# A vision-tower kernel's front part reordered: split terms on GpSimd, exponents released apart, sines first, and half of a tile's normalisation on ScalarE

## The chip, the cores and the metric

The kernel runs on the 8 cores of one Trainium2 chip, each with its own share of the batch and no exchange between them. Time is the device time of the slowest core in microseconds, the median of several executions. PE is TensorE (matmuls; PEld is its weight load), DVE is VectorE, ACT is ScalarE, POOL is GpSimd, and SP (SyncE) issues most DMAs.

## The reference

The computation is one layer of a tower on 32 x 64 tokens of width 1024. First the tokens themselves are generated from complex poles (this is the stage that the change touches); then a normalisation, two kinds of attention on the same projections, a residual, a second normalisation and a gated low-rank layer.

```python
def tokens(A_abslog, A_phase, C, L=1024):      # A: 64 x 64 poles
    dtA = log(exp(A_abslog + 1j * A_phase))
    Cc = (C[..., 0] + 1j * C[..., 1]) * (A - 1.0) / dtA
    K = exp(dtA[:, :, None] * arange(L))       # pole, position
    return 2.0 * einsum('chn,hnl->chl', Cc, K).real

h = tokens(...)
h = h + attention(layernorm(h), Wq, Wk, Wv, Wo)
h = h + ffn(layernorm(h), gate_w, base_w, base_b, lora_A, lora_B)
```

## The kernel before, in words

A core has 4 sequences of 64 tokens, so 256 tokens in two tiles of 128. Every engine has one stream of instructions written out by hand in `build`, and semaphores tie the streams together; what stands first in a stream runs first.

**Tokens stage.** A position l is split as 64·a + b (a coarse, b fine; in the code `COARSE` is 16 and `FINE` 64). The coarse factors are made directly on VectorE and ScalarE from `params` (log magnitude `la`, phase `u`). The fine ones come from TensorE: `params` is split into three bf16 terms (`terms`, lines 398 to 403, on VectorE), these are transposed (L253), copied back (L408, `terms_copied`) and multiplied by a constant matrix `outer` that a DMA brings in (`outer_in`). Four matmuls of 512 columns (L258) give the fine phases, four more (`exponent(q)`, L261) the fine exponents, one for each of four chunks q of poles. The exponents of chunks 0 and 1 are repeated, `UNREAD` = 24 matmuls in all, and only the last releases ScalarE (`logs`); the repetitions are not read. ScalarE takes the exponentials (`decays`, L311), sines and cosines (`trig_fine`, L329 to L334).

For each chunk VectorE forms the real coarse factor `gre` (`real`, L370 to L378, semaphore `g_re`), multiplies the fine cosines by their magnitudes (`cosines`, L383, `fine_re`), and for chunks 2 and 3 adds up the imaginary factor (`imaginary_sum`, L388 and L391, `g_im`) from a product that GpSimd has made (`imaginary`, L238 to L241, `g_pool`). GpSimd also multiplies the fine sines by their magnitudes (`sines`, L246, `fine_im`). TensorE then sums over the poles in 64x64 fp32 products (`products`, L284): each group of 32 matmul records is one `products(q, i)`; chunks 0 and 1 have three groups, chunks 2 and 3 two. Between two groups stand 6 unread exponents (`BETWEEN`), which wait for all decays.

**Norm stage.** The tokens are copied out, transposed to rows (L481), and their statistics taken (L497 to L506, once for each tile). `normalise` (VectorE, L514) normalises the two halves of tile 0, `normalise_act` (ScalarE, L518 to L524) those of tile 1. TensorE transposes them back (L536, four for each half of a tile, in the order half 0 of tile 0, half 0 of tile 1, half 1 of tile 0, half 1 of tile 1), ScalarE rounds them to fp16 (`high`, L549, `x_high`), VectorE keeps the rest (`low`, L554, `x_low`). The first matmuls of the attention (L791 to L793) wait for half 0 of both tiles.

**Weights.** SP loads the first group of attention weights in four transfers of 768 KB right after `params`, `x` and `ident`; GpSimd splits them (L635) after the tokens stage. The next eight transfers wait for the last product of the tokens stage.

## Time and profile before

| | us |
|---|---|
| median of 3 runs | 314.96 (314.8 to 316.01) |
| the profiled execution, its own time | 314.54 |
| its span, slowest core (core 2) | 312.8 |
| spans of all cores | 311.7 to 312.8 |
| PE busy | 296.8 (95%) |
| DVE busy | 242.0 (77%) |
| ACT busy | 188.7 (60%) |
| POOL busy | 77.1 (25%) |

The span is what the profiler sees from the first to the last instruction of a core; the execution's own time has 1.7 us more around it. The granted TensorE clock is 1.00 on every core. Busy shares are averages over stages: whether an engine's work costs time is read from the chain of waits.

### The profile page before, as it was taken

Reading aid. Unit: us, or ns where it says so; the run is one execution under the profiler, and the core shown is the slowest. Engines: PE = TensorE matmul, PEld = TensorE weight load, DVE = VectorE, ACT = ScalarE, POOL = GpSimd, SP = SyncE. Lnnn points to the kernel's source line nnn. Section 1 sums busy time; section 2 is a strip of 40 time slices with the busy share of each in tenths; the row PEclk is TensorE's granted clock in tenths of the full one; section 3 lists DMA queues with packets and bytes.
Section 4 is the critical chain, followed back from the end, with each engine's and each line's share of the span. In section 5 each row is a group of like instructions: output and inputs, shape, how many; then the busy total and the mean of one; then the engine's idle time right before and its main releaser. Section 6 shows DMA issues by size and latency. Waiting matters only on the chain.

```text
span 312.8 us, 6157 instructions; the slowest of 8 cores (311.7 to 312.8 us)
## 1 busy us (share of the span) xinstructions
PE 296.8 (95%) x2164; PEld 172.5 (55%) x2164; DVE 242.0 (77%) x439; ACT 188.7 (60%) x584; POOL 77.1 (25%) x75
## 2 busy tenths in 40 slices
PE   0987799999999999999999999999999999999995
PEld 0367674764764855855756656655454444445542
DVE  5897786899899899899899899747564999656331
ACT  6986654579879979889889889856522000021100
POOL 0699910184212231240200000073030000001130
PEclk9999999999999999999999999999999999999999
DMA  5920899997616607606616500699919980000003
GB/s 130 310 74 5 218 304 350 273 339 220 192 68 180 220 6 202 203 1 201 203 13 203 189 3 1 193 296 358 328 56 313 310 291 12 0 0 2 0 2 134
DMA packets 10367, 50.09 MB, mean 160 GB/s; under 512 B 1536, under 2 KB 2176, under 8 KB 8288
## 3 DMA queue, kind: packets, MB, share of 16 engines
q1 hardware_dynamic: 10080, 49.29, 50.6%
q10 hardware_dynamic: 256, 0.40, 0.6%
q8 instruction: 18, 0.29, 0.4%
q14 instruction: 13, 0.11, 0.1%
HBM read 48.64 MB, written 1.05 MB: 159 GB/s over the span
## 4 chain that ended last, share of the span: by engine, by line
PE 85%; DVE 6%; ACT 3%; DMA 2%; POOL 2%; issue 1%; ACTq 0%; DVEq 0%; POOLq 0%
PE bank L1143 18%; PE bank L791 13%; PE bank L792 12%; PE bank L793 12%; PE bank L904 3%; PE bank L887 3%; PE bank L1179 2%; PE bank L1178 2%; PE bank L1180 2%; PE bank L261 2%; PE bank L841 2%; PE bank L843 2%; DMA base_parts<-in_outer 2%; PE bank L284 2%; PE bank L885 2%; DVE group L651 1%
## 5 line engine op out<-in xcount | busy, mean ns | idle before, releaser
L791 PE MATMUL bank<-group,x_high 128*128 128x256 bf16 (+1 forms) x256 | 84.0, 328 | 1.0 <-DVE x_low L554 1.0
L792 PE MATMUL bank<-group,x_high 128*128 128x256 f16 (+1 forms) x256 | 83.8, 327 | 0.0
L793 PE MATMUL bank<-group,x_low 128*128 128x256 bf16 (+1 forms) x256 | 83.8, 327 | 0.0
L651 DVE TENSOR_TENSOR group<-group 128x1536 f16<-128x1536 f32 x24 | 42.6, 1775 | 0.0
L705 POOL TENSOR_TENSOR base_parts<-base_parts 128x512 f16<-128x512 f32 x16 | 22.6, 1437 | 59.8 <-DVE work L1065 59.8
L791 PEld LDWEIGHTS bank<-group,x_high 128*128 128x128 f16 x256 | 24.9, 97 | 21.7 <-issue 8.2
L657 ACT ACTIVATE group<-group 128x1536 bf16<-128x1536 bf16 x24 | 35.3, 1495 | 0.0
L793 PEld LDWEIGHTS bank<-group,x_low 128*128 128x128 f16 x256 | 24.9, 97 | 17.2
L1143 PE MATMUL bank<-group,oT 128*128 128x512 bf16 (+1 forms) x144 | 33.3, 387 | 0.0
L792 PEld LDWEIGHTS bank<-group,x_high 128*128 128x128 f16 x256 | 24.9, 97 | 13.7
L705 POOL TENSOR_TENSOR group<-group 128x512 f16<-128x512 f32 x12 | 12.3, 1052 | 67.5 <-DMA group<-in_wo 52.0
L1143 PE MATMUL bank<-base_parts,oT 128*128 128x512 bf16 x112 | 26.8, 388 | 0.0
L922 ACT ACTIVATE work<-bank,work 128x128 f32<-128x128 f32 x64 | 22.7, 373 | 2.7 <-issue 1.4
L1143 PEld LDWEIGHTS bank<-group,oT 128*128 128x128 bf16 x144 | 13.7, 96 | 18.3 <-issue 0.3
L937 ACT ACTIVATE work<-bank,work 128x64 f32<-128x64 f32 x64 | 19.4, 330 | 5.6 <-DVE work L1036 5.5
L1196 ACT ACTIVATE work<-work,eps 128x1 f32<-128x1 f32 x2 | 0.6, 294 | 36.5 <-DVE work L1227 36.5
L971 ACT ACTIVATE work<-bank 128x512 f16<-128x512 f32 (+1 forms) x32 | 17.4, 595 | 6.5 <-PE bank L843 6.5
L1238 POOL TENSOR_TENSOR h_rows<-h_rows,bias 128x1024 f32<-128x1024 f32 x2 | 4.8, 2394 | 65.4 <-DVE work L1279 65.4
L930 ACT ACTIVATE work<-work 128x128 f32<-128x128 f32 x64 | 20.7, 423 | 0.2 <-DVE work L1022 0.2
L1143 PEld LDWEIGHTS bank<-base_parts,oT 128*128 128x128 bf16 x112 | 10.4, 96 | 14.2 <-issue 1.4
L635 DVE TENSOR_TENSOR group<-group 128x1024 f16<-128x1024 f32 (+1 forms) x12 | 18.0, 1642 | 0.0
L986 ACT ACTIVATE oT<-bank 128x256 bf16<-128x256 f32 x32 | 10.8, 402 | 11.4 <-PE bank L904 11.4
(198 smaller groups left out, 577.1 us busy)
## 6 DMA issues: line engine op xcount, KB each, us to landing
group<-in_wqkv SPq DMA_DIRECT2D x32, 768.0 KB, 6.2
group<-in_wo SPq DMA_DIRECT2D x9, 1024.0 KB, 13.0
base_parts<-in_wo SPq DMA_DIRECT2D x7, 1024.0 KB, 26.5
group<-in_base SPq DMA_DIRECT2D x8, 512.0 KB, 7.7
out_rows<-h_rows SPq DMA_DIRECT2D x4, 256.0 KB, 2.0
ag<-in_ag SPq DMA_DIRECT2D x1, 544.0 KB, 24.2
bias<-in_base_b SPq DMA_DIRECT2D x1, 512.0 KB, 23.0
lb<-in_lb SPq DMA_DIRECT2D x1, 512.0 KB, 25.4
```

Of the source, the lines that this page charges most:

```text
L635: last = engine.tensor_tensor(rest, part, high, ALU.subtract)
L651: nc.vector.tensor_tensor(packed(g, i)[1], words, halves(words)[0], ALU.subtract).then_inc(w_ready, 1)
L657: nc.scalar.activation(packed(g, i)[0], halves(words)[0], ACT.Copy).then_inc(w_high, 1)
L705: last = engine.tensor_tensor(rest, part, high, ALU.subtract)
L791: mm(out, xh[:, c, tok], wv[0], start=(c == first), stop=False, skip_group_check=True)
L792: mm(out, xh[:, c, tok], wv[1], start=False, stop=False, skip_group_check=True)
L793: last = mm(out, xl[:, c, tok], wv[0], start=False, stop=(c == KC - 1), skip_group_check=True)
L922: last = a(E[:, p, h, :], QP[p][:, h * DH:(h + 1) * DH], ACT.Exp, bias=qnb[:, p, h:h + 1], accum_out=qsum[:, p, h:h + 1])
L930: last = a(E[:, p, h, :], E[:, p, h, :], ACT.Copy, scale=qrs[:, p, h:h + 1])
L937: last = a(Es[:, p, j, :], SC[:, j, :], ACT.Exp, bias=snb[:, p, j:j + 1], accum_out=ssum[:, p, j:j + 1])
L971: a(dst.rearrange("p b h t -> p h b t"), src[:].rearrange("p h (b t) -> p h b t", b=2), ACT.Copy).then_inc(qt_copied, 1)
L1143: last = nc.tensor.matmul(Y[t][y][:], m.oT[:, t, head, :], w, start=(head == 0 and part == 0), stop=(head == HEADS - 1 and part == 1))
```

## The change

Seven edits, all ahead of the attention.

1. The three terms are made by GpSimd (`split`), four operations one after the other, each waiting for the last; VectorE goes straight on to the coarse phases and copies the transposed terms only after three small operations that stood behind the copy.
2. SP waits for `outer` to land (`arranged`) before it issues the first weights.
3. The unread exponents: 16 of chunk 1, then that of chunk 0, which releases the first decay alone; then 12 of chunk 1, the last of which releases the second. That makes 29 in place of 24.
4. GpSimd does the sines of chunk 1 before the imaginary product of chunk 2.
5. VectorE does the sum of a chunk (L391) behind the first product of the next chunk (`real_first`) instead of directly behind its own product.
6. VectorE normalises half 0 of tile 0 and both halves of tile 1; ScalarE half 1 of tile 0.
7. ScalarE computes that half's shift between the two tiles' roots.

```diff
 APART = 2
-UNREAD = 24
...
+    def arranged(sp):
+        sp.wait_ge(outer_in, 16)
...
         nc.gpsimd.affine_select(m.identb[:], m.identb[:], [[1, P]], ALU.is_equal, 0.0, base=0, channel_multiplier=-1).then_inc(m.identb_made, 1)
+
+    def split(pool):
+
+        g = nc.gpsimd
+        pool.wait_ge(link, 1)
+        g.tensor_copy(terms[:, :, 0, :], params).then_inc(pool_link, 1)
+        pool.wait_ge(pool_link, 2)
+        g.tensor_tensor(rest, params, terms[:, :, 0, :], ALU.subtract).then_inc(pool_link, 1)
+        pool.wait_ge(pool_link, 3)
+        g.tensor_copy(terms[:, :, 1, :], rest).then_inc(pool_link, 1)
+        pool.wait_ge(pool_link, 4)
...
-        pool.wait_ge(pool_link, 2)
...
+        pool.wait_ge(pool_link, 5)
...
-        for i in range(UNREAD):
-            last = exponent(i % 2)
-        last.then_inc(logs, 2)
+        for i in range(UNREAD[0]):
+            exponent(1)
+        exponent(0).then_inc(logs, 1)
+        for i in range(UNREAD[1]):
+            last = exponent(1)
...
-        def real(q):
+        def real_first(q):
             positive(dve, g_re, q)
             v.tensor_tensor(q1, outer_of(0, q), inner(pre_psum, q), ALU.mult)
+
+        def real(q):
+
             if q == 0:
                 dve.wait_ge(fine_turns, 3)
...
-        def imaginary_sum(q):
+        def imaginary_second(q):
             dve.wait_ge(g_re, q + 1)
             dve.wait_ge(fine_re, q + 1)
-            after(done(v.tensor_tensor(q4_psum, outer_of(1, q), inner(pre_psum, q), ALU.mult)))
+            return done(v.tensor_tensor(q4_psum, outer_of(1, q), inner(pre_psum, q), ALU.mult))
+
+        def imaginary_sum(q, second):
+            after(second)
             dve.wait_ge(g_pool, q + 1)
...
-        after(done(v.tensor_copy(terms[:, :, 0, :], params)))
-        after(done(v.tensor_tensor(rest, params, terms[:, :, 0, :], ALU.subtract)))
-        c = done(v.tensor_copy(terms[:, :, 1, :], rest))
-        w1 = done(v.tensor_tensor(t1, u.unsqueeze(2).broadcast_to([P, HJ, MC]), mc, ALU.mult))
-        after(c)
-        v.tensor_tensor(terms[:, :, 2, :], rest, terms[:, :, 1, :], ALU.subtract).then_inc(terms_ready, 1)
-        after(w1)
+        after(done(v.tensor_tensor(t1, u.unsqueeze(2).broadcast_to([P, HJ, MC]), mc, ALU.mult)))
         after(done(v.tensor_scalar(c1, t1, MAGIC, None, ALU.add)))
         v.scalar_tensor_tensor(flat(t1), flat(c1), MAGIC, flat(t1), ALU.subtract, ALU.subtract).then_inc(coarse_turns, 1)
-        dve.wait_ge(terms_t, 1)
-        v.tensor_copy(factors_t[0:KT], terms_psum).then_inc(terms_copied, 1)
         dve.wait_ge(coarse_turns, 1)
         v.tensor_scalar(w, t1[:, :, COARSE], -2 * PI, None, ALU.mult)
         c = done(v.tensor_tensor(den, la, la, ALU.mult))
         after(c)
         v.tensor_tensor(den2, w, w, ALU.mult)
+        dve.wait_ge(terms_t, 1)
+        v.tensor_copy(factors_t[0:KT], terms_psum).then_inc(terms_copied, 1)
         dve.wait_ge(dec_done, 1)
         dve.wait_ge(coarse_trig, 1)
...
         for q in range(CHUNKS):
+            real_first(q)
+            if second is not None:
+                imaginary_sum(q - 1, second)
             real(q)
             if q == 0:
                 reduced(3)
             cosines(q)
-            if q >= APART:
-                imaginary_sum(q)
-
-    return dict(multipliers=multipliers, sync=sync, summed=summed, unit=unit, powers=powers, inputs=inputs,
+            second = imaginary_second(q) if q >= APART else None
+        imaginary_sum(CHUNKS - 1, second)
+
+    return dict(multipliers=multipliers, sync=sync, arranged=arranged, summed=summed, unit=unit, split=split, powers=powers, inputs=inputs,
...
     PER = HALF // FINE
+    BY_DVE = [(0, 0), (1, 0), (1, 1)]
...
-        v = nc.vector
-        dve.wait_ge(rs_ready, 1)
-        dve.wait_ge(var_ready, 1)
-        for j in range(2):
-            v.tensor_scalar(xn[:, 0, half(j)], R[0][j][:], mv[:, 0, 0:1], rs[:, 0, :], ALU.subtract, ALU.mult).then_inc(xn_ready[0], 1)
+        for t, j in BY_DVE:
+            dve.wait_ge(rs_ready, t + 1)
+            dve.wait_ge(var_ready, t + 1)
+            nc.vector.tensor_scalar(xn[:, t, half(j)], R[t][j][:], mv[:, t, 0:1], rs[:, t, :], ALU.subtract, ALU.mult).then_inc(xn_dve, 1)
+
+    def shifted(act):
+
+        nc.scalar.activation(shift[:, 0:1], mv[:, 0, 0:1], ACT.Copy, scale=-1.0).then_inc(negated, 1)
+        act.wait_ge(negated, 1)
+        act.wait_ge(rs_ready, 1)
+        nc.scalar.activation(shift[:, 1:2], shift[:, 0:1], ACT.Copy, scale=rs[:, 0, :]).then_inc(shift_ready, 1)
     def normalise_act(act):
-
-        nc.scalar.activation(shift[:, 0:1], mv[:, 1, 0:1], ACT.Copy, scale=-1.0).then_inc(negated, 1)
-        act.wait_ge(negated, 1)
-        act.wait_ge(rs_ready, 2)
-        nc.scalar.activation(shift[:, 1:2], shift[:, 0:1], ACT.Copy, scale=rs[:, 1, :]).then_inc(shift_ready, 1)
         act.wait_ge(shift_ready, 1)
-        for j in range(2):
-            nc.scalar.activation(xn[:, 1, half(j)], R[1][j][:], ACT.Identity, bias=shift[:, 1:2], scale=rs[:, 1, :]).then_inc(xn_ready[1], 1)
+        nc.scalar.activation(xn[:, 0, half(1)], R[0][1][:], ACT.Identity, bias=shift[:, 1:2], scale=rs[:, 0, :]).then_inc(xn_act, 1)
     def unread(pe):
...
             for t in range(TILES):
-                pe.wait_ge(xn_ready[t], j + 1)
+                if (t, j) in BY_DVE:
+                    pe.wait_ge(xn_dve, BY_DVE.index((t, j)) + 1)
+                else:
+                    pe.wait_ge(xn_act, 1)
...
             sp.dma_start(m.ident[:], io["ident"]).then_inc(m.ident_in, 16)
+            tok["arranged"](sp)
             for piece in LOADS[:PAIRS]:
...
         def _(pool):
             tok["unit"](pool)
+            tok["split"](pool)
             tok["inputs"](pool)
             tok["powers"](pool)
             tok["imaginary"](pool, 0)
             tok["sines"](pool, 0)
             tok["imaginary"](pool, 1)
+            tok["sines"](pool, 1)
             tok["imaginary"](pool, 2)
-            tok["sines"](pool, 1)
             tok["sines"](pool, 2)
             tok["imaginary"](pool, 3)
             tok["sines"](pool, 3)
...
                     tok["copy"](act, q, 1)
-            for t in range(TILES):
-                norm["root"](act, t)
+            norm["root"](act, 0)
+            norm["shifted"](act)
+            norm["root"](act, 1)
```

VectorE at the start of the program, rows of before (lines 394 to 413: scaling of the phase, coarse exponents, the terms, coarse phases, the copy of the transposed terms, three small operations):

```order
L394 TENSOR_SCALAR work<-work 128x32
L396 TENSOR_TENSOR work<-work 128x544
L398 CAST work<-work 128x2x32
L399 TENSOR_TENSOR work<-work 128x64
L400 CAST work<-work 128x2x32
L401 TENSOR_TENSOR work<-work 128x544
L403 TENSOR_TENSOR work<-work 128x2x32
L405 TENSOR_SCALAR work<-work 128x544
L406 SCALAR_TENSOR_TENSOR work<-work 128x544
L408 COPY work<-bank 96x256
L410 TENSOR_SCALAR work<-work 128x32
L411 TENSOR_TENSOR work<-work 128x32
```

and of the changed kernel (L420 is L396, L422 to L424 are L401 to L406, L431 is the copy):

```order
L418 TENSOR_SCALAR work<-work 128x32
L420 TENSOR_TENSOR work<-work 128x544
L422 TENSOR_TENSOR work<-work 128x544
L423 TENSOR_SCALAR work<-work 128x544
L424 SCALAR_TENSOR_TENSOR work<-work 128x544
L426 TENSOR_SCALAR work<-work 128x32
L427 TENSOR_TENSOR work<-work 128x32
L429 TENSOR_TENSOR work<-work 128x32
L431 COPY work<-bank 96x256
L435 TENSOR_TENSOR work<-work 128x32
```

The four operations on terms have left; the copy has moved from before to behind the three operations of 32 columns.

GpSimd in the tokens stage, from the imaginary product of chunk 0 on (L238 and L239, or L241 alone for chunks 2 and 3, are `imaginary`; L246 is `sines`), before:

```order
L238 TENSOR_TENSOR base_parts<-base_parts,work 128x512
L239 TENSOR_TENSOR base_parts<-base_parts,work 128x512
L246 TENSOR_TENSOR work<-work 128x512
L238 TENSOR_TENSOR base_parts<-base_parts,work 128x512
L239 TENSOR_TENSOR base_parts<-base_parts,work 128x512
L241 TENSOR_TENSOR base_parts<-base_parts,work 128x512
L246 TENSOR_TENSOR work<-work 128x512 x2
L241 TENSOR_TENSOR base_parts<-base_parts,work 128x512
L246 TENSOR_TENSOR work<-work 128x512
```

and changed (L253, L254 and L256 for `imaginary`, L261 for `sines`):

```order
L253 TENSOR_TENSOR base_parts<-base_parts,work 128x512
L254 TENSOR_TENSOR base_parts<-base_parts,work 128x512
L261 TENSOR_TENSOR work<-work 128x512
L253 TENSOR_TENSOR base_parts<-base_parts,work 128x512
L254 TENSOR_TENSOR base_parts<-base_parts,work 128x512
L261 TENSOR_TENSOR work<-work 128x512
L256 TENSOR_TENSOR base_parts<-base_parts,work 128x512
L261 TENSOR_TENSOR work<-work 128x512
L256 TENSOR_TENSOR base_parts<-base_parts,work 128x512
L261 TENSOR_TENSOR work<-work 128x512
```

The sines of chunk 1 have moved ahead of the imaginary product of chunk 2; the operations are the same.

VectorE at the end of the tokens stage, before, from the cosines of chunk 2 (L383) to the sum of chunk 3:

```order
L383 TENSOR_TENSOR work<-bank,work 128x512
L388 TENSOR_TENSOR bank<-base_parts,bank 128x512
L391 TENSOR_TENSOR base_parts<-base_parts,bank 128x512
L370 TENSOR_TENSOR base_parts<-base_parts,bank 128x512
L376 TENSOR_TENSOR bank<-base_parts,bank 128x512
L378 TENSOR_TENSOR base_parts<-base_parts,bank 128x512
L383 TENSOR_TENSOR work<-bank,work 128x512
L388 TENSOR_TENSOR bank<-base_parts,bank 128x512
L391 TENSOR_TENSOR base_parts<-base_parts,bank 128x512
```

The changed kernel has the same nine operations; the sum of chunk 2 (L391) has moved behind L370, the first product of chunk 3.

ScalarE in the norm stage, before (roots L504 and L506, shift L518 and L521, normalisation L524), and then changed:

```order
L504 ACTIVATE n_sd<-n_mv,eps 128x1
L506 ACTIVATE n_rs<-n_sd 128x1
L504 ACTIVATE n_sd<-n_mv,eps 128x1
L506 ACTIVATE n_rs<-n_sd 128x1
L518 ACTIVATE n_shift<-n_mv 128x1
L521 ACTIVATE n_shift<-n_shift,n_rs 128x1
L524 ACTIVATE base_parts<-bank,n_shift,n_rs 128x512 x2
L549 ACTIVATE x_high<-bank 128x16x32 x4
```

```order
L527 ACTIVATE n_sd<-n_mv,eps 128x1
L529 ACTIVATE n_rs<-n_sd 128x1
L540 ACTIVATE n_shift<-n_mv 128x1
L543 ACTIVATE n_shift<-n_shift,n_rs 128x1
L527 ACTIVATE n_sd<-n_mv,eps 128x1
L529 ACTIVATE n_rs<-n_sd 128x1
L547 ACTIVATE base_parts<-bank,n_shift,n_rs 128x512
L575 ACTIVATE x_high<-bank 128x16x32 x4
```

One of the two normalisations of 512 columns has left ScalarE, and the shift stands between the roots.

## Rows read from the trace of the kernel before

**Rows 1.** Chain of waits up to the attention: start us, us, what

```profile
1.24 6.37 DMA base_parts<-in_outer
...
7.75 1.86 PE bank L258 x4
9.61 6.95 PE bank L261 x24
...
16.59 2.18 ACT work L311 x4
...
20.04 1.03 POOL base_parts L238
```

**Rows 2.** Timeline, 3 to 8 us: start, us, engine line op, form, idle before

```profile
3.07 0.73 DVE L396 TENSOR_TENSOR work<-work 128x544 f32<-128x544 f32 x1 [0.18 <-DMA work<-in_mult]
...
4.51 1.28 ACT L1449 ACT_TABLE_LOAD   x1
...
6.19 0.28 DVE L408 COPY work<-bank 96x256 bf16<-96x256 bf16 x1
6.31 0.66 ACT L316 ACTIVATE work<-work 128x544 f32<-128x544 f32 x1 [0.52 <-DVE work L406]
...
6.70 0.20 DVE L413 TENSOR_TENSOR work<-work 128x32 f32<-128x32 f32 x1
```

**Rows 3.** Groups by line: count, busy us, mean ns, idle before

```profile
L230 POOL TENSOR_TENSOR base_parts<-base_parts 128x128 f32<-128x128 f32 x1 | 1.0, 1016 | 0.1
...
L226 POOL TENSOR_TENSOR base_parts<-work 128x128 f32<-128x128 f32 x2 | 0.8, 414 | 9.2 <-DVE work L429 9.2
```

**Rows 4.** The same for VectorE, first 40 us

```profile
L434 DVE TENSOR_TENSOR bank<-work 128x512 f32<-128x512 f32 x1 | 1.0, 953 | 0.0
...
L433 DVE TENSOR_TENSOR bank<-work 128x512 f32<-128x512 f32 x1 | 0.7, 693 | 0.0
```

**Rows 5.** Timeline, 14.5 to 31 us, the four computing engines

```profile
14.53 1.28 ACT L1456 ACT_TABLE_LOAD   x1
...
17.29 0.69 DVE L383 TENSOR_TENSOR work<-bank,work 128x512 f32<-128x512 f32 x1 [0.57 <-ACT work L311]
...
23.09 2.50 POOL L246 TENSOR_TENSOR work<-work 128x512 f32<-128x512 f32 x2
...
24.42 5.82 PE L284 MATMUL bank<-base_parts,work 64*64 64x64 f32 x192 [0.80 <-POOL work L246]
...
25.07 0.69 DVE L376 TENSOR_TENSOR bank<-base_parts,bank 128x512 f32<-128x512 f32 x1
...
27.91 0.69 DVE L391 TENSOR_TENSOR base_parts<-base_parts,bank 128x512 f32<-128x512 f32 x1
```

**Rows 6.** Timeline, unread exponents of TensorE in the stretch from 14.66 us

```profile
14.44 1.89 PE L261 MATMUL bank<-base_parts,work 96*128 96x512 bf16 x8
```

**Rows 7.** Timeline of the norm stage

```profile
34.60 1.49 DVE L514 TENSOR_SCALAR base_parts<-bank,n_mv,n_rs 128x512 f32<-128x512 f32 x2
...
35.05 0.20 ACT L506 ACTIVATE n_rs<-n_sd 128x1 f32<-128x1 f32 x1
...
35.42 0.66 PE L536 MATMUL bank<-ident,base_parts 128*128 128x128 f32 x4 [0.55 <-DVE base_parts L514]
...
36.53 1.53 PE L536 MATMUL bank<-ident,base_parts 128*128 128x128 f32 x12 [0.45 <-ACT base_parts L524]
...
37.04 2.05 ACT L549 ACTIVATE x_high<-bank 128x512 f16<-128x512 f32 x4
```

**Rows 8.** Timeline, from the rest of the split inputs on

```profile
37.67 2.48 DVE L554 TENSOR_TENSOR x_low<-bank,x_high 128x512 f16<-128x512 f32 x4 [1.58 <-ACT x_high L549]
...
39.10 0.28 PE L791 MATMUL bank<-group,x_high 128*128 128x256 bf16 x1 [1.04 <-DVE x_low L554]
```

**Rows 9.** Stretches of core 2: PE, PEld, DVE, ACT, POOL busy, clock, DMA

```profile
39.00:312.00 273.00, 269.46 (x1742) 153.62 (x1742) 212.90 (x371) 159.63 (x537) 48.23 (x40) 1.00 0.52 162
```

**Rows 10.** GpSimd's split of the first weights

```profile
27.80 12.03 POOL L635 TENSOR_TENSOR group<-group 128x512 f16<-128x512 f32 x12
```

8 lines of the change are left out of this document (6 added, 2 removed).

## The prediction

> **What bounds the kernel now.** I read the chain of waits first [rows 1]. The reader should see that it changes engines often up to 39 us and hardly at all after. The stretches say why: from 39 us on TensorE is busy 269.5 of 273.0 us at a granted clock of 1.00 [rows 9], so nothing the change does can be lost or gained there except by the attention's start, at 39.10 [rows 8]. The change is worth what it takes off that start, and every time below is one of its stations. In order they are: the landing of `outer` at 7.61 (1.24 + 6.37), four phase matmuls from 7.75, 24 unread exponents to 16.56, four decays from 16.59 [rows 1], GpSimd's products to 24.34, TensorE's last 192 products from 24.42 to 30.24 [rows 5], and then the norm stage to 39.10.
>
> I then read the timeline of the other engines for what stands close behind each of those waits, because a wait that is removed only exposes the next. Three are close. VectorE's last sum (L391) starts at 27.91 and ends at 28.60, while TensorE's last group of 32 products starts about 5.82 / 192 x 32 = 0.97 before its end, at 29.27 [rows 5]: only 0.7 us to spare. ScalarE is through with its table load at 15.81 (14.53 + 1.28) [rows 5] and waits for the exponents until 16.59. And the phase matmuls' other input, the copied terms, is there at 6.47 [rows 2], 1.1 us before `outer`.
>
> **Terms on GpSimd, the copy moved, `outer` alone.** VectorE loses four operations of about 0.2 us each (one on 32 columns takes 0.20 [rows 2]). They overlap a little; I put 0.6 us on what they cost the coarse phases, which ScalarE waits for at 6.31 [rows 2]. Call D the time by which that wait ends sooner. It has a floor on ScalarE: its table load runs to 5.79 [rows 2], so D is at most 6.31 - 5.82 = 0.49. Its other bound is interference. GpSimd's subtraction of 128 columns took 1016 ns while VectorE worked on two operands of `work`, against 414 ns for a product of the same size before [rows 3], and VectorE's second such operation took 953 ns against 693 for the first [rows 4]: 0.26 us for one GpSimd operation. The four new operations have 64 columns and run beside four VectorE operations of that kind (L396 is one, 0.73 us [rows 2]). At half of 0.26 each they take 0.52 back, at the whole 1.04. So D lies between -0.4 and 0.49; the half is the nearest in size and gives 0.08, and since some will fall into gaps I take 0.15.
>
> The Trainium skill (SBUF — State Buffer, section "SBUF: two separate sides") says that VectorE with two SBUF inputs and GpSimd exclude each other for a whole instruction, whoever comes first. The rows agree in kind. By that rule each of the four would hold VectorE for its full length, about 0.2 us, so D would be 0.6 - 0.8 = -0.2 and the sum 0.35 us smaller.
>
> The copy now comes behind the operation that starts at 6.70: 6.70 + 0.10 to start, 0.28 to copy [rows 2], 0.14 to TensorE (7.61 to 7.75 [rows 1]), so the phase matmuls start at 7.2 - D = 7.05, if the terms and `outer` are there. GpSimd's four operations begin near 2.95. At 0.4 each they end at 4.6, at 1.0 each at 7.0. The first is covered; the second would put the start at about 8. Now `outer` shares the transfer engines with four weight transfers; after the change it has only `params`, `x` and `ident` beside it. No row shows it alone: it lands no later than now (7.61), and hardly before the 4 us at which small inputs are worked on (L396 at 3.07 had its own by then). Anything up to 6.9 is hidden by the copy. The weights start some 5 us later, but GpSimd first needs them at 27.80 [rows 10], so that costs nothing.
>
> **Exponents apart.** The matmuls from 7.75 to 16.59 are 28, in 8.84 us. Now there are 33 up to the second release. Late in the stretch one takes at most 1.89 / 8 = 0.24 [rows 6], and 512 columns at 2.4 GHz are 0.21; five more are 1.1 us. The second decay can start at 7.05 + 8.84 + 1.1 = 17.0. Before, it started at 16.59 + 2.18 / 4 = 17.13, so this gains 0.1 only. The first decay is no longer tied to it: its matmul is the 21st and done before 15, so it starts when ScalarE is free, at 15.83 - D. VectorE's 0.57 wait for it (L383 at 17.29 [rows 5]) goes, and VectorE runs on about 0.6 + D earlier.
>
> **Sines first.** GpSimd is busy without a break from its first product on, so all it does shifts by D. The sines of chunk 1 now start where the imaginary product of chunk 2 did, 20.04 + 2 x 1.03 = 22.10 [rows 1], and end at 22.10 + 1.25 = 23.35 - D (two take 2.50 [rows 5]) in place of 24.34. TensorE had waited 0.80 for them [rows 5]; it now arrives at 24.42 - 0.80 - 0.1 = 23.5 and does not wait. By TensorE alone the products end at 23.5 + 5.82 = 29.3.
>
> But the imaginary product of chunk 2 now ends where those sines did, 24.35 - D, and VectorE's sum of chunk 2, which used to have it in time, must wait for it: what VectorE had won is lost here. From this sum on: the next operation needs its result, 0.69 + 0.03; from there to the last sum's start is 27.91 - 25.07 = 2.84 as now (L376 to L391 [rows 5]); the last sum takes 0.69. So 24.40 - D + 0.72 + 2.84 + 0.69 = 28.65 - D, against 28.60 before. The last 32 products follow at 28.75 - D and end at 29.72 - D, later than the 29.3 of TensorE alone. The tokens stage ends at 29.72 - D against 30.24: 0.52 + D = **0.67 us earlier**. The moved sum itself (edit 5) gains nothing: it saves a dependent gap and opens another.
>
> **The norm stage.** Up to the roots nothing moves. Before, ScalarE's two normalisations let TensorE transpose half 0 of tile 1 at 36.53, and ScalarE rounded first at 37.04 [rows 7]. Now VectorE's second normalisation starts at 34.60 + 0.71 = 35.31, when the second root is just ready (35.05 + 0.20 = 35.25), takes 0.78 and lets TensorE start at 36.14; four transposes take 0.66 [rows 7], so at 36.80. ScalarE is free then: it has one normalisation from 35.2 to 36.0, and rounds the first half at 36.1, the second at 36.83. The rest follows 37.67 - 37.04 = 0.63 later, takes 0.69, and TensorE starts 0.13 after it: 38.28, against 39.10 [rows 8]. That is **0.82 us earlier**. VectorE's third normalisation ends at 36.80, just as the first rest could start (36.75), and the second rest, which TensorE waits for, starts only at 37.46: that wait covers it, and without it it would cost its 0.78. GpSimd's split of the first weights ends at 39.83 [rows 10], 3.3 us before TensorE needs its last quarter; the margin shrinks to about 2.
>
> **The sum.** 0.67 + 0.82 = 1.49 us off a span of 312.8, so 311.3, and with the 1.7 around it 313.0 for the profiled execution (314.54). The median of 3 is 0.4 higher: 314.96 - 1.5 = **313.5 us**.
>
> **The rivals.** A measurement of this kernel tells about 0.5% (1.6 us) from no change, and the forecast lies just inside.
> - *No interference.* GpSimd's four operations fall into VectorE's gaps and D is 0.49: 0.34 more, 313.1. The constant form of GpSimd's other products beside VectorE speaks for it, rows 3 and 4 against.
> - *The start of TensorE doesn't move.* `outer` lands at 7.6 anyway, or the terms are late. At a start of 7.75 the second decay comes at 17.7, TensorE's path ends at 30.0, and only 0.24 + 0.82 are left: 313.9. With the terms at 7.0 and a start of 8 it is 314.2.
> - *The gain is spent in the attention.* The second and third group's transfers start with the last product, so 0.8 us less ahead of it now. If the attention waits for one, the 0.82 goes: 314.3. Against it: TensorE stands only 3.5 us in all of 273 [rows 9].
> - *Slower: the clock of the products.* TensorE reaches its 2.4 GHz pace only during the unread exponents (four phase matmuls take 1.86, at most 0.47 each and near the 0.43 of 512 columns at 1.2 GHz; later one takes at most 0.24 [rows 1, 6]). If the new order leaves it idle so that the 320 products of the tokens stage run at 1.2 GHz, they take twice 9.7 us, and the time is up to 322. It is slower than before by 0.5% from about 100 such products (3.1 us at 0.030) on. The profile of before shows no fall at stalls of 0.8 us, and the new stalls are no longer.
>
> **The numbers.** Forecast (D from -0.2 to 0.4) 0.58, of which 0.25 fall past 0.5%; no interference 0.18, nearly all past it; start not moved 0.12; gain spent 0.05; clock 0.07. So faster 0.42, same 0.50, slower 0.08. The forecast's own range is 312.9 to 314.0; the range to state takes in the first three cases: 312.6 to 314.8.
>
> **What would show it.** Right: the coarse-phase wait of ScalarE ends between 5.8 and 6.3; phase matmuls start near 7.0; the first decay at about 15.7, the second near 17.0; a wait of VectorE for GpSimd ahead of the sum of chunk 2, near 24.3; TensorE waiting shortly for the last sum; last product at 29.6; the attention at 37.6. Wrong: a TensorE start later than 7.7, the decays released later than before, products 0.06 us apart, or an attention start moved by 1.5 with a total that is not.

## The result

| | before | changed |
|---|---|---|
| median of 6 runs each, us | 315.07 (314.57 to 316.01) | 313.73 (313.35 to 314.14) |
| ratio, 95% interval | | 0.9955 (0.9938 to 0.9972) |
| the profiled execution, us | 314.54 | 314.14 |
| its slowest core's span | 312.8 | 312.4 |
| its cores' spans | 311.7 to 312.8 | 310.3 to 312.4 |

Forecast were 313.5 and a change inside 0.5%. Beside the six runs of before that were timed with it, the changed kernel is 0.45% faster, 1.3 us. Those six runs lie a little high: 70 later runs of before have a median of 314.7, and against them the change is worth 1.0 us (a ratio of 0.9966, of means). So the time moved by 1.0 to 1.3 us where the sum said 1.49. Runs in which the cores of one die ran at a lower clock throughout, some per cent longer, are left out of every figure here. The profiled execution is one of the longer ones: its slowest core gained 0.4 us, its fastest 1.4. So the page of the slowest core tells less here than the cores side by side do.

The chain of waits of the slowest core after the change (start us, us, what), to be held against [rows 1]:

```profile
1.24 6.07 DMA base_parts<-in_outer
...
7.44 1.87 PE bank L273 x4
9.30 8.75 PE bank L276 x29
...
18.08 0.61 ACT work L329
...
21.60 7.61 PE bank L302 x256
...
29.30 1.16 PE bank L302 x32
...
35.49 0.82 DVE base_parts L536
...
37.05 0.61 ACT x_high L575
...
37.68 0.70 DVE x_low L580
```

`outer` lands at 7.31, 0.30 us sooner. The unread exponents then run to 18.05 and only then the second decay starts. The last 32 products (29.30) start 0.14 behind the end of VectorE's last sum, as forecast, and the norm stage runs through VectorE's second normalisation (35.49), as forecast. But the second decay was forecast for 17.0. Other cores show where that lies. The spans of four cores, with their mean granted clock:

```profile
core 0: 310.3 us, clock 1.000
...
core 2: 312.4 us, clock 0.998
...
core 5: 312.2 us, clock 1.000
...
core 7: 310.7 us, clock 0.999
```

I read the same stations on each core of this execution (start of the phase matmuls, of the second decay, end of the last product, start of the attention, span, and what of the span lies behind that start):

| core | phase matmuls | second decay | products end | attention | span | rest |
|---|---|---|---|---|---|---|
| 0 | 6.65 | 15.94 | 29.45 | 37.51 | 310.3 | 272.8 |
| 1 | 7.52 | 16.58 | 29.46 | 37.52 | 311.0 | 273.5 |
| 2 | 7.44 | 18.08 | 30.46 | 38.52 | 312.4 | 273.9 |
| 3 | 6.59 | 17.08 | 29.46 | 37.53 | 310.6 | 273.0 |
| 4 | 6.70 | 17.40 | 29.77 | 37.83 | 310.8 | 272.9 |
| 5 | 7.35 | 17.90 | 30.28 | 38.34 | 312.2 | 273.8 |
| 6 | 6.69 | 15.92 | 29.71 | 37.77 | 311.0 | 273.2 |
| 7 | 7.23 | 17.31 | 29.69 | 37.75 | 310.7 | 273.0 |

Before, the attention started at 38.7 to 39.6 and the rest was 272.9 to 273.7. The second decay lay between 16.1 and 18.0 there, 16.8 in the mean; after the change it is 17.0 in the mean, so it has come no sooner, though the phase matmuls start 0.3 us sooner in the mean. On core 2, the core of the forecast, the products even end 0.2 us later than before (30.46 against 30.24); on the median core they end 0.4 us sooner (29.7 against 30.1).

Two things separate the slowest core from the others, as they did before. The first is the second decay. On core 2 sixteen matmuls from the first phase matmul on were spaced 0.43 us, the pace of 1.2 GHz, before the pace of 2.4 GHz came (0.21 to 0.22); on core 0 it was ten, on core 1 nine. The second is the rest behind the attention's start: cores 1, 2 and 5 lose 0.7 to 1.1 us there.

ScalarE's decays (L329) and what waits later, timeline of core 0:

```profile
15.15 0.60 ACT L329 ACTIVATE work<-bank 128x512 f32<-128x512 f32 x1
...
15.94 1.68 ACT L329 ACTIVATE work<-bank 128x512 f32<-128x512 f32 x3 [0.18 <-PE bank L276]
...
23.82 0.69 DVE L415 TENSOR_TENSOR base_parts<-base_parts,bank 128x512 f32<-128x512 f32 x1 [0.72 <-POOL base_parts L256]
...
28.30 1.15 PE L302 MATMUL bank<-base_parts,work 64*64 64x64 f32 x32 [0.37 <-DVE base_parts L415]
```

and of core 2:

```profile
15.49 0.60 ACT L329 ACTIVATE work<-bank 128x512 f32<-128x512 f32 x1 [0.25 <-PE bank L276]
...
18.08 1.68 ACT L329 ACTIVATE work<-bank 128x512 f32<-128x512 f32 x3 [1.99 <-PE bank L276]
...
22.83 0.69 DVE L404 TENSOR_TENSOR work<-bank,work 128x512 f32<-128x512 f32 x1 [1.44 <-ACT bank L352]
```

Core 0 shows the forecast's picture: VectorE waits 0.72 us for GpSimd's product ahead of the sum of chunk 2, at 23.82, and TensorE waits 0.37 for the last sum. Cores 1 and 6 show it too (0.41 and 0.72, then 0.37). On core 2 ScalarE waits 1.99 us for the exponents; its later sines are late, and VectorE waits 1.44 for those. TensorE's products end 1.0 us later than on core 0.

The norm stage of core 2 (timeline), for [rows 7, 8]:

```profile
34.81 2.21 DVE L536 TENSOR_SCALAR base_parts<-bank,n_mv,n_rs 128x512 f32<-128x512 f32 x3
...
35.63 2.25 PE L562 MATMUL bank<-ident,base_parts 128*128 128x128 f32 x16 [0.55 <-DVE base_parts L536]
36.32 2.30 ACT L575 ACTIVATE x_high<-bank 128x512 f16<-128x512 f32 x4 [0.20 <-PE bank L562]
...
38.52 0.27 PE L817 MATMUL bank<-group,x_high 128*128 128x256 bf16 x1 [0.63 <-DVE x_low L580]
```

From the end of the products to the attention it takes 38.52 - 30.46 = 8.06 us, on every core within 0.02; before it was 39.10 - 30.24 = 8.86.

Where the rest differs, GpSimd splits the low-rank weights (`ag`, then `lb`) beside VectorE. Core 5 after the change, first GpSimd, then VectorE's split of weights in that stretch (timelines):

```profile
63.73 4.65 POOL L661 TENSOR_TENSOR lb<-lb 128x256 f16<-128x256 f32 x4
```

```profile
64.99 2.16 DVE L677 TENSOR_TENSOR group<-group 128x1536 f16<-128x1536 f32 x1
```

The same on core 3 before, which lost nothing there:

```profile
59.99 2.33 POOL L635 TENSOR_TENSOR lb<-lb 128x256 f16<-128x256 f32 x4
```

```profile
64.86 1.75 DVE L651 TENSOR_TENSOR group<-group 128x1536 f16<-128x1536 f32 x1
```

On core 5 the four splits of `lb` take 4.65 us and VectorE's operation beside them 2.16; on core 3 before they start 4.9 us ahead of that operation in place of 1.3, take 2.33, and VectorE's operation takes 1.75. They start when `ag` has landed, which is at another point of VectorE's stream on each core. The kernel before has VectorE's 2.16 or 2.17 on its cores 0, 2, 4 and 7, but only 2 and 7 lose time by it (a rest of 273.7 and 273.3 in place of 273.0).

### The profile page after: what moved, and what is told of

It reads as the page before. It is cut to its first block, busy times and chain, and to the rows that moved or that the text cites. A ratio compares the mean times of both kernels' runs of the same rounds, so it can differ in the third digit from the quotient of the medians.

```text
span 312.4 us, 6169 instructions; the slowest of 8 cores (310.3 to 312.4 us)
## 1 busy us (share of the span) xinstructions
PE 298.4 (96%) x2169; PEld 173.2 (55%) x2169; DVE 242.7 (78%) x436; ACT 188.4 (60%) x583; POOL 79.7 (26%) x79
## 2 busy tenths in 40 slices
DMA packets 10367, 50.09 MB, mean 160 GB/s; under 512 B 1536, under 2 KB 2176, under 8 KB 8288
## 4 chain that ended last, share of the span: by engine, by line
PE 87%; DVE 6%; DMA 2%; ACT 2%; issue 1%; ACTq 0%; DVEq 0%
PE bank L1169 18%; PE bank L817 13%; PE bank L818 12%; PE bank L819 12%; PE bank L276 3%; PE bank L302 3%; PE bank L930 3%; PE bank L913 3%; PE bank L1206 2%; PE bank L1205 2%; PE bank L1204 2%; PE bank L869 2%; PE bank L867 2%; DMA base_parts<-in_outer 2%; PE bank L911 2%
```

## The experiments

All were timed in five rounds beside the kernel before. The row "changed" goes by its own six runs of before, the others by 21 to 27 later ones; so their ratios are better held against 0.9966 than against 0.9955, and best by the columns of spans. Since the time is that of the slowest of 8 cores, I also took from every run the span of each core. The table has the ratio to before with its interval, the median over all cores of all runs, the mean of the slowest core's span, and the share of cores whose mean granted clock was under 0.9965 (more than 2 us of the span at half clock).

| kernel | ratio (95%) | median core | slowest | low clock |
|---|---|---|---|---|
| before (70 runs) | 1 | 312.2 | 313.0 | 18% |
| changed | 0.9955 (0.9938 to 0.9972) | 310.7 | 312.0 | 0 of 48 |
| e1 norm only | 1.0007 (0.9994 to 1.0020) | 311.5 | 313.4 | 15% |
| e2 tokens only | 0.9968 (0.9956 to 0.9980) | 311.4 | 312.2 | 0 |
| e3 24 unread | 0.9955 (0.9939 to 0.9970) | 310.8 | 311.9 | 6% |
| e4 terms on VectorE | 0.9961 (0.9946 to 0.9976) | 311.3 | 312.0 | 0 |
| e5 late splits | 0.9941 (0.9928 to 0.9954) | 310.65 | 311.1 | 0 |
| e6 early matmuls | 0.9996 (0.9983 to 1.0008) | 310.7 | 312.9 | 66% |
| e7 sines as before | 0.9962 (0.9949 to 0.9975) | 310.9 | 311.7 | 0 |
| e8 weights at once | 0.9986 (0.9976 to 0.9996) | 311.0 | 312.6 | 0 |
| e9 before, late splits | 0.9993 (0.9981 to 1.0005) | 312.1 | 312.8 | 21% |
| e10 norm, 29 unread, late splits | 0.9972 (0.9960 to 0.9983) | 311.5 | 312.1 | 0 |
| e11 late splits, 16 + 8 | 0.9933 (0.9920 to 0.9947) | 310.5 | 310.8 | 0 |
| e12 sum directly | 0.9980 (0.9969 to 0.9991) | 311.3 | 312.3 | 0 |

The last column overstates what the clock costs. Of the 101 low cores in the 70 runs of before, 87 have a mean clock of 0.992 to 0.995 and a median span of 312.1, like the others; only the 14 at 0.989 or less are longer, 313.45. The slowest core was a low one in 15 of the 70 runs, and without the low cores the slowest would be 312.9 in place of 313.0.

**e1 and e2: the two halves apart.** e1 is the kernel before with edits 6 and 7 (the norm stage of the changed kernel), e2 the changed kernel with the norm stage of before.

> The kernel before with edits 6 and 7 alone (VectorE normalises three halves, ScalarE one; the shift between the roots). The prediction's term: the attention starts 0.8 us earlier than before on every core, relative to the end of the tokens stage (8.05 us after it in place of 8.86), and the time is 314.2 against 315.0 of before, ratio 0.9975. Rival (the whole measured gain of 0.45% is this stage, and the tokens edits give nothing on the slowest core): ratio 0.9955, the same as the whole change.

> The changed kernel with its norm stage as before, so edits 1 to 5 alone. The prediction's term: 0.67 us, ratio 0.998. What the trace of the changed kernel suggests: the products' end moves by 0.6 to 1.0 us on cores whose TensorE clock rises early and by 0.2 us or nothing the other way on those where it rises late, and as the time is that of the slowest core, the ratio is 0.998 to 1.000. Rival (the norm stage is the whole gain): 1.000.

The median core gives the sum: 312.2 before, 0.7 less with the norm edits, 0.8 less with the tokens edits, 1.5 less with both; forecast were 0.82, 0.67 and 1.49. The slowest core does not. The norm edits alone gave nothing, against both expectations, and even on top of the tokens edits they take 0.3 us off the slowest core (312.2 to 312.0), where no core has a low clock. In the profiled execution of e1, core 7 shows one cause (stretches: width, busy time of PE, PEld, DVE, ACT, POOL, granted clock, DMA):

```profile
12.00:18.00 6.00, 4.65 (x37) 2.06 (x36) 5.63 (x10) 5.95 (x11) 5.78 (x7) 1.00 0.85 275
18.00:22.00 4.00, 4.00 (x36) 1.95 (x33) 3.93 (x7) 3.99 (x7) 4.00 (x4) 0.52 0.05 14
22.00:26.00 4.00, 4.00 (x98) 4.00 (x96) 3.79 (x7) 2.75 (x5) 4.00 (x5) 0.63 0.01 2
26.00:31.00 5.00, 5.00 (x178) 5.00 (x176) 1.79 (x3) 2.70 (x5) 5.00 (x6) 1.00 0.01 3
```

Core 2 in the same execution, for the second stretch:

```profile
18.00:22.00 4.00, 3.99 (x89) 3.03 (x90) 3.93 (x7) 3.97 (x7) 4.00 (x4) 1.00 0.02 6
```

On core 7 the pace of 2.4 GHz had come after 10 matmuls, so the 24 unread exponents were done by 15.3, and TensorE then waited 1.15 us for a decay. It was busy 4.65 of 6.00 us, and then the granted clock was 0.52 and 0.63: half, 1.2 GHz, for much of the products. They ended at 31.64 in place of 30.0 to 30.7. This is the rival on the slow side of the prediction, in a kernel with the number of unread exponents of before. The profiled execution of before had no such core, but 54 of its 70 runs had at least one with a low clock.

It is the smaller cause, though. In eight of e1's twelve runs the slowest core had a clock of 1.00, at up to 314.0, and without the low cores the slowest would still be 313.05 in the mean, 0.35 less than with them and no less than before (312.9). Those cores were not in the profiled execution, so what held them is not shown. The likeliest is the splits of `lb` and `ag`: with the attention 0.8 us earlier, VectorE's stream meets them at another point, the rest behind the attention's start has been up to 274.5 and 274.7 where they met (e8, e3), and the kernels without that meeting (e5, e10, e11) have no core more than about 1 us above their median.

**e3: fewer unread exponents.**

```diff
-UNREAD = 16, 12
+UNREAD = 16, 7
```

> The changed kernel with 7 in place of 12 unread exponents ahead of the second release, so 24 in all as before. Theory (the second release is late where the TensorE clock rises late, 16 matmuls at half pace): the second decay starts 1.1 us earlier on every core (5 matmuls at 0.21), on the cores that rise late at about 17.0 in place of 18.1, the products end there about 0.8 earlier, and the slowest core gains 0.3 to 0.8 us on the changed kernel: ratio to before 0.993 to 0.9955. Rival (the five more were needed to keep TensorE at its full pace): it falls back to half pace at the gap before the next exponent, the products take longer than 9.0 us from the first that is released to the last, and the ratio is above 0.9955.

The second decay starts at 15.7 to 16.9 in place of 15.9 to 18.1, as the theory has it, and the attention at 37.5 to 38.0 on every core. Yet the slowest core stays at 311.9. The low clock, which is back on 3 of 48 cores (6%), is not what takes the gain: none of the three was the slowest of its run. In the profiled execution the two slowest cores, 5 and 6, have a rest of 274.5 and 274.7, and there the splits fall on VectorE's operation (core 6, span 312.7, GpSimd and VectorE in the timeline):

```profile
65.14 4.39 POOL L661 TENSOR_TENSOR lb<-lb 128x256 f16<-128x256 f32 x4
```

```profile
64.60 2.19 DVE L677 TENSOR_TENSOR group<-group 128x1536 f16<-128x1536 f32 x1
```

So a late second decay is not all that holds the slowest core; with it gone, the splits still do. e11 takes both away.

**e4: terms back on VectorE.** The four operations and the copy stand where they stood before.

> The changed kernel with edit 1 undone: VectorE makes the terms and copies them right away, as before; all else as changed. The prediction: D was 0.15, so the coarse phases' wait of ScalarE ends 0.15 us later than in the changed kernel and the time rises by 0.15, ratio 0.996. What the trace of the changed kernel shows in its place: D was about 0.5 (ScalarE starts at 5.7 against 6.2), so here it starts at 6.2, and GpSimd and VectorE run 0.5 us later up to the products; the time rises by up to 0.5, ratio 0.9955 to 0.9975. Rival (the products' end hangs on TensorE's second release, which this does not touch): no change against the changed kernel, 0.9955, with the same start of the attention on the cores that rise late.

ScalarE's coarse phases start at 6.0 to 6.6 in place of 5.6 to 5.9, and the median core takes 0.6 us more. So D is 0.5 to 0.6, not 0.15. Counted from ScalarE's first operation of 544 columns the wait ends after 1.97 us on every core of the changed kernel and after 2.48 on every core of e4 and of before: D = 0.51. The slowest core doesn't move (312.0): its second decay is at 17.8 at the latest here, 18.1 in the changed kernel, and its rest 273.4 at most against 273.9. The timeline of the changed kernel, core 2, shows why D was that large:

```profile
3.00 0.73 DVE L420 TENSOR_TENSOR work<-work 128x544 f32<-128x544 f32 x1
3.06 0.76 POOL L219 CAST work<-work 128x64 bf16<-128x64 f32 x1 [1.69 <-DVE work L418]
3.64 0.76 DVE L422 TENSOR_TENSOR work<-work 128x544 f32<-128x544 f32 x1
...
3.91 0.65 POOL L221 TENSOR_TENSOR work<-work 128x64 f32<-128x64 f32 x1
...
4.44 1.28 ACT L1477 ACT_TABLE_LOAD   x1
4.62 0.35 POOL L223 CAST work<-work 128x64 bf16<-128x64 f32 x1
...
5.05 0.74 POOL L225 TENSOR_TENSOR work<-work 128x64 bf16<-128x64 f32 x1
...
5.73 0.66 ACT L334 ACTIVATE work<-work 128x544 f32<-128x544 f32 x1
...
7.44 1.01 PE L273 MATMUL bank<-base_parts,work 96*128 96x512 bf16 x2 [1.08 <-DMA base_parts<-in_outer]
```

Three of GpSimd's operations on 64 columns take 0.65 to 0.76, as long as VectorE's beside them, the third of the four 0.35; VectorE's take 0.73 to 0.76, against 0.72 to 0.73 before. Here GpSimd bears nearly the whole conflict. What sets D is ScalarE's own table load: it ends at 5.72, and the coarse phases start at 5.73. That is the floor of 0.49 which the forecast named. VectorE's four operations of 544 columns end 0.56 us sooner than before, counted from the first, close to the 0.6 of the forecast without interference.

Core 6 of the same execution is the one on which GpSimd's first operation starts ahead of VectorE's (timeline):

```profile
3.09 0.24 POOL L219 CAST work<-work 128x64 bf16<-128x64 f32 x1 [1.71 <-DVE work L418]
3.10 0.81 DVE L420 TENSOR_TENSOR work<-work 128x544 f32<-128x544 f32 x1
```

GpSimd's takes 0.24 there in place of 0.76, and VectorE's 0.81 in place of 0.73. The Trainium skill (SBUF — State Buffer, section "Who interferes with whom") says that the one that issues second blocks; the trace agrees in who pays, since on core 2 each of GpSimd's operations that started inside one of VectorE's ended with or behind it, and on core 6 VectorE, starting second, took longer. That VectorE would pay 0.2 us for each of the four the trace does not show: by their durations it is 0.05 for all four together on seven cores and 0.19 on core 6.

**e5, e9: the splits of `ag` and `lb` later**, in the changed kernel and in that of before.

```diff
-            for x in range(2):
-                wts["low_aux"](pool, ("ag", "lb")[x])
             for x in range(WO_POOL):
                 for i in range(WO_PARTS):
                     wo["low_pool"](pool, x, i)
+            for x in range(2):
+                wts["low_aux"](pool, ("ag", "lb")[x])
```

> The changed kernel with GpSimd's splits of the low-rank weights (ag, lb; 8 operations) moved behind those of the output weights, so away from the stretch from 61 to 69 us. Theory: on some cores (before: 2, 4, 7; changed: 1, 2, 5) 0.5 to 1.0 us is lost there because these splits, whose start hangs on a landing, fall on VectorE operations that TensorE waits for; moved away, all cores keep their distance to the attention's start (273.0 us from it to the end of the span), the slowest core gains 0.5 to 0.9 and the ratio to before is 0.993 to 0.994. Rival (the loss has another cause, say a late landing of the third group's weights): the loss at 62 to 69 us stays on some cores, ratio 0.9955.

> The kernel before with the splits of ag and lb moved behind those of the output weights (the edit of the late-splits run, without the change). Theory (their collision with VectorE costs 0.7 to 1.1 us on some cores whatever the front part does): the spread between the median core and the slowest falls from 0.9 to about 0.5, ratio to before 0.998 to 0.9985. Rival (only the changed kernel's earlier attention start runs into these splits): no change, 1.000.

In e5 the rest behind the attention's start is 272.7 to 273.1 on all cores in place of 272.8 to 273.9, the spans in the profiled execution are 310.4 to 310.9, and the ratio is 0.9941. The median core stays where it was; the slowest gains 0.9 us (312.0 to 311.1). So the splits made most of the gap of 1.3 us between the two in the changed kernel. VectorE's operation is short again (core 5, timeline):

```profile
63.88 1.75 DVE L677 TENSOR_TENSOR group<-group 128x1536 f16<-128x1536 f32 x1
```

In e9 the rest is 272.7 to 273.1 on the eight cores in place of 272.9 to 273.7, but the time hardly moves: 0.9993, where 0.998 to 0.9985 was expected. Now the clock is in the way: 21% of the cores have the low clock, and in five of e9's ten runs such a core is the slowest. Without the low cores the slowest is 312.3 in e9 and 312.9 before, so the splits cost 0.5 us there too.

**e6: matmuls from the start.** 36 unread matmuls of 128 columns ahead of the transposes, 6 behind.

```diff
+WARM = 36, 6
...
+    def warm():
+        nc.tensor.matmul(logs_of[0][:, 0:P], m.identb[:], m.identb[:], start=True, stop=True, skip_group_check=True)
...
         pe.wait_ge(m.identb_made, 1)
+        for _ in range(WARM[0]):
+            warm()
         pe.wait_ge(terms_ready, 1)
...
+        for _ in range(WARM[1]):
+            warm()
```

> The changed kernel with 36 unread matmuls of 128 columns ahead of the terms' transposes and 6 behind them, so that TensorE works from 1.5 us on and its clock rises earlier. Theory (a late rise delays the second release): the phase matmuls and exponents run at 0.21 each from early on, the second decay starts at 15.7 to 16.5 on every core, the slowest core's attention starts as early as the best one's now (37.5 to 37.8 in place of 38.5), and the ratio to before is 0.992 to 0.9945. Rival (the rise comes at the same time whatever TensorE did before, or the extra work delays the transposes): the phase matmuls start later or still take 0.43 each, ratio 0.9955 or above.

The second decay started at 15.4 to 16.4 on seven cores (18.1 on one), as the theory has it, and the kernel still fell back to the time of before. With the exponents done early TensorE waited longer for the decays, 2.06 us on core 6 against 0.39 on core 0 of the changed kernel. Core 6, stretches:

```profile
12.00:18.00 6.00, 3.73 (x40) 1.85 (x40) 5.63 (x9) 5.95 (x10) 5.86 (x6) 0.99 0.98 292
18.00:22.00 4.00, 4.00 (x32) 1.95 (x30) 3.93 (x7) 3.99 (x7) 4.00 (x5) 0.50 0.17 52
```

Core 5 in the same execution, for the same two stretches:

```profile
12.00:18.00 6.00, 3.73 (x37) 1.73 (x37) 5.63 (x10) 5.95 (x11) 5.84 (x6) 1.00 0.93 275
18.00:22.00 4.00, 3.92 (x91) 2.88 (x89) 3.93 (x7) 3.99 (x7) 4.00 (x5) 1.00 0.07 16
```

Core 6 was busy 3.73 of 6.00 us, then its granted clock was 0.50, and its attention started at 39.44. Core 5 was busy the same 3.73 us and kept 1.00. So less work goes with the fall, but the busy time of this stretch alone doesn't decide it, and what does is open. Two thirds of the cores had the low clock, and in ten of the twelve runs one of them was the slowest; without them the slowest would be 311.6, less than the 312.0 of the changed kernel. The early rise did what it was to do, and in this kernel the falls behind it cost more than it gave.

**e7, e8, e12: edits 4, 2 and 5 undone**, one at a time: the imaginary product of chunk 2 ahead of the sines of chunk 1 again; `arranged` left out; the sum directly behind its product.

> The changed kernel with edit 4 undone: the imaginary product of chunk 2 before the sines of chunk 1. The prediction: TensorE waits for these sines again, until 24.35 - D, about 23.8; its last 192 products then end at 29.7, equal to what VectorE's sum allows, so the time changes by 0.2 or less; ratio 0.995 to 0.9965. On cores whose second release is late TensorE arrives after the sines anyway and nothing changes. Rival (the order of the sines carries the tokens part's gain): 0.8 us later on every core, ratio 0.998.

> The changed kernel with edit 2 undone: SP issues the first weights at once, so outer shares the transfers again. The prediction: outer lands no later than 7.6 then; phase matmuls start at 7.0 to 8.1 in place of 6.6 to 7.5, the second release is 0.4 us later, and with it the products' end on cores that rise late: time up by 0.2 to 0.4, ratio 0.9965 to 0.997. Rival (the transfers of outer, x and ident are slow by themselves, and the weights do not delay them): phase matmuls start where they do now, no change, 0.9955.

> The changed kernel with edit 5 undone: VectorE's sum of a chunk directly behind its product. The prediction: the moved sum gains nothing, so the ratio stays at 0.9955 and the median core within 0.15 us. Where VectorE waits for GpSimd's product ahead of the sum of chunk 2 (the cores whose second release is early), the first product of chunk 3 now stands behind that wait and not ahead of it: the wait grows from 0.72 to about 1.3, and the end of the products there moves by up to 0.5 us. Rival (the order carries a gain on every core): median core 0.3 or more slower.

e7: 0.2 us on the median core, as forecast. e8: 0.3 on the median core and 0.6 on the slowest. `outer` lands late on some cores; core 1 (timeline):

```profile
8.21 1.86 PE L273 MATMUL bank<-base_parts,work 96*128 96x512 bf16 x4 [1.34 <-DMA base_parts<-in_outer]
```

against 6.6 to 7.5 on the cores of the changed kernel. Part of the 0.6 may be the splits again: the slowest core of that execution, 5, starts its phase matmuls at 7.7 and has a rest of 274.5. e12: 0.6 us on the median core. VectorE's wait for GpSimd is longer, since the first product of chunk 3 no longer covers it (core 3, timeline):

```profile
23.74 0.69 DVE L415 TENSOR_TENSOR base_parts<-base_parts,bank 128x512 f32<-128x512 f32 x1 [1.30 <-POOL base_parts L256]
...
28.62 1.15 PE L302 MATMUL bank<-base_parts,work 64*64 64x64 f32 x32 [0.37 <-DVE base_parts L415]
```

The wait is 1.30 where it was 0.72 on core 0, and the last products start at 28.62 where they start at 28.30. It is seen on all eight cores of e12 (waits of 0.62 to 1.31, and each time TensorE then waits for the last sum), in the changed kernel on three. From the sum of chunk 2 to that of chunk 3 it takes 4.05 us in e12 and 3.64 in the changed kernel.

The costs of undoing edits 1, 2, 4 and 5 one at a time add up to 1.7 us on the median core (0.6, 0.3, 0.2, 0.6), while all of the tokens edits together gave 0.8. They are not terms of one sum: each is worth what it is worth with the others in place, and the five more exponents take some back.

**e10 and e11: what the balance gives.** e10 is e1 with `UNREAD` 29 and the late splits, e11 is e5 with 16 + 8.

> The norm stage's edits alone, with the late splits and with 29 unread exponents in place of 24. Theory (these edits do give 0.8 us on each core, and the run without the other two edits hid it behind cores whose granted clock fell or whose splits collided): no core with a mean clock under 0.9965, the median core at 311.5 plus up to 0.6 for the five more exponents, the slowest within 0.7 of it, ratio to before 0.996 to 0.9985. Rival (the norm edits give nothing on the slowest core for a reason of their own): ratio of the before kernel with late splits or above, 0.999 to 1.001.

> The changed kernel with the late splits and 16 + 8 unread exponents in place of 16 + 12. Theory (what is left between the slowest and the median core is the late second release): the second decay 0.85 us earlier where the clock rises late, attention there at 37.6 to 37.9 in place of up to 38.2, ratio to before 0.993 to 0.994. Rival (four fewer let TensorE run out of work and the granted clock falls on some cores, as with 24): cores with a mean clock under 0.9965 appear, and the ratio is 0.994 to 0.996.

e10 has no low clock on any of 80 cores and a ratio of 0.9972, where the same norm edits with 24 exponents gave 1.0007. Since e1, with the same norm edits and 24 exponents, has the low clock on 15% and e9, with the late splits and 24, on 21%, it is the five more exponents that keep the clock up. The norm edits show in the time once neither the clock nor the splits make the slowest core; how the 1.3 us between e1 and e10 (313.4 to 312.1) divide is told only roughly: 0.35 by the low cores of e1, the rest most likely by the splits. e11 is the fastest kernel of the study, 0.9933: each of its five times (312.3 to 312.8) is below each of the changed kernel's six (313.35 to 314.14). Its interval overlaps that of e5, so the four fewer exponents are not shown to help, only to do no harm. Its slowest core is 0.3 us behind the median one, against 1.3 in the changed kernel.

## Why the prediction was right, and where it was not

- *The sum.* 1.49 us forecast, 1.5 on the median core, 1.1 on the mean of the slowest core, 1.0 to 1.3 between the times. The term of the norm stage held by its own mechanism: 0.82 against 0.80 in the trace (8.86 to 8.06) and 0.7 in e1. The term of the tokens stage, 0.67 against 0.8 in e2, came out by luck: it was 0.52 + D, and D was larger by 0.36 while the other part was smaller. In the one profiled execution of each kernel the products end only 0.4 us sooner on the median core.
- *D, the gain of the coarse phases.* Mis-sized: 0.15 forecast, 0.51 in the trace, 0.6 on the median core in e4. The step was "at half of 0.26 each they take 0.52 back": VectorE gave back 0.05, on core 6 0.19. The rival "no interference" is right on D, though GpSimd was interfered with, and its 313.1 wasn't reached.
- *The other part of the tokens stage, 0.52.* With D at 0.5 the products would have ended at 29.2. On core 0, where the forecast's chain holds, they end at 29.45. The sum of chunk 2 starts at 23.82, near the 23.9 of the forecast with that D; from there to the last sum it takes 3.64 in place of 3.56, TensorE starts 0.15 behind the last sum's end in place of 0.1, and the last 32 products take 1.15 in place of 0.97, which was a sixth of a row of 192 without a stop. The start was favourable too: 30.24 is core 2 of before, the median core there was at 30.1.
- *Start of the phase matmuls.* 7.05 forecast, 6.6 to 7.5. On cores 1, 2, 5 and 7 `outer` still set it, on the others the copied terms.
- *The second decay.* 17.0 forecast. The eight cores lie between 15.9 and 18.1, with a mean of 17.0. The step that failed is that one core's count of slow matmuls stood for all, and the time is that of the core with the most. Before, the eight cores had a mean of 16.8, so the gain of 0.1 that the forecast took from core 2 was a loss of 0.2 in the mean.
- *VectorE waits for GpSimd ahead of the sum of chunk 2, TensorE for the last sum.* Seen on cores 0, 1 and 6 (0.72, 0.41 and 0.72, then 0.37). The end of the products, 29.57 forecast, was 29.45 to 29.77 on six cores and 30.3 and 30.5 on the two with a late second decay.
- *"The moved sum itself (edit 5) gains nothing".* Wrong: e12 shows 0.6 us. The sum of the forecast had the wait for GpSimd's product, but not that the first product of chunk 3 would otherwise stand behind it, so edit 5 was not credited with covering it.
- *Nothing lost or gained behind 39 us "except by the attention's start".* Wrong for single cores: up to 0.7 us before and 1.1 in the changed kernel go where the splits of `lb` meet VectorE. Moving the splits gave the slowest core 0.9 us in the changed kernel (e5) and 0.5 before (e9, without the low cores).
- *The slow rival, clock.* It was given 0.07, on the ground that the profile of before showed no fall. It did not come in the changed kernel (0 of 48 cores), but it is there in the kernel before, in e1, e3, e6 and e9. It costs little in the mean: 0.15 us of the slowest core of before, 0.35 of e1's, but 1.3 in e6. The five more unread exponents, costed as a delay only, were also what keeps the clock up; the forecast had no term for that.

So the size came out on the median core, in the norm stage by the mechanism and in the tokens stage by errors that cancelled. The slowest core gained 0.4 us less than the median one: the end of the low clock gave it about 0.15, the splits cost it about 0.4 more than before (0.9 against 0.5), and the rest most likely lies in the late second decay, which no run isolates.

## What to carry to other kernels

A time that is the slowest of eight cores is made of a median core and a gap; read the same station on all cores before adding up an edit, since an edit can be worth its full sum on the median core and nothing in the time. Unread matmuls have two sides: with 24 of them here some cores fell to half clock and with 29 none did (as long as none were added ahead of the transposes, e6), but those ahead of a release delay it on the cores whose clock rises late. Work of GpSimd whose start hangs on a landing belongs where no critical VectorE operation stands beside it. And a forecast that comes out is to be checked term by term: two of its errors can be of one size.

## What the runs showed of the hardware

- In one execution of one kernel the number of matmuls at the pace of 1.2 GHz after the first phase matmul was 9 to 16 on the eight cores, the rise came 3.7 to 6.8 us after it. The profile's granted clock reads 1.00 in that stretch too (core 2, 8 to 12 us), so only the spacing of 0.43 us shows the pace. The Trainium skill (TensorE: Matmul & The Clock Gate, section "Part 1: The HAM clock gate (the "warmup" mystery)") says that the number of slow matmuls of the same kernel changes from run to run; here it also differs from core to core of a run.
- The granted clock fell to half on cores that had been busy 4.65 and 3.73 of 6.00 us, and stayed at 1.00 on another that had been busy 3.73. On the first of them the products ended 0.9 to 1.6 us behind those of the other cores of its execution.
- Three of GpSimd's operations on 64 columns took 0.65 to 0.76 us on core 2, where they started inside one of VectorE's on 544 columns with two inputs, and VectorE's were at most 0.04 longer; the one that started beside VectorE's with one input took 0.35. Where GpSimd's started first, by 0.01 us on core 6, it took 0.24 and VectorE's 0.81 in place of 0.73.
- Beside GpSimd's splits of `ag` and `lb`, which follow each other without a gap, VectorE pays more: 2.16 in place of 1.75 us for its split of 1536 columns, and 1.75 again once they are moved (e5).
